# Causal row maxima: two heads of the short tile in one bank, and the maxima turned by one-column matmuls in every group

**Trace summary.** The page is one execution under the profiler, slowest core; times in us unless marked ns, Lnnn a source line. Parts: engine busy times, 40 slices in busy tenths (PEclk is TensorE's granted clock), DMA queues, the critical chain, the costliest instruction groups (busy, mean ns, idle before and its releaser), DMA issues.

```text
span 385.3 us, 7667 instructions; the slowest of 8 cores (383.6 to 385.3 us)
## 1 busy us (share of the span) xinstructions
PE 348.5 (90%) x2815; PEld 235.5 (61%) x2815; DVE 258.5 (67%) x638; ACT 195.2 (51%) x340; POOL 131.2 (34%) x265
## 2 busy tenths in 40 slices
PE   5997889989989989789799899999979997989995
PEld 2555434444444444349698675677756877878995
DVE  5566889879988898108765785675127685498841
ACT  1364035636774656876072449755525544245450
POOL 3144001020643264120331174828704203436450
PEclk9998899999999999999899999999999999999999
DMA  7469996750000000000001997951670000000000
GB/s 227 119 87 126 130 127 72 259 193 3 2 0 2 2 0 3 3 0 4 2 0 37 111 108 112 233 173 50 206 269 1 2 0 3 2 0 1 2 29 27
DMA packets 16458, 26.26 MB, mean 68 GB/s; under 512 B 2650, under 2 KB 11802, under 8 KB 15650
## 3 DMA queue, kind: packets, MB, share of 16 engines
q1 hardware_dynamic: 16246, 25.76, 33.8%
q10 hardware_dynamic: 176, 0.02, 0.0%
HBM read 16.49 MB, written 0.53 MB: 44 GB/s over the span
## 4 chain that ended last, share of the span: by engine, by line
PE 66%; DVE 18%; ACT 7%; issue 5%; POOL 2%; ACTq 0%; POOLq 0%; DVEq 0%
PE banks L829 10%; PE banks L805 8%; PE banks L769 7%; DVE nmx_causal L1077 6%; PE banks L245 5%; PE banks L742 4%; PE banks L1245 4%; PE banks L2221 3%; PE banks L310 3%; PE banks L767 3%; PE banks L759 2%; PE banks L854 2%; PE banks L1917 2%; PE banks L840 2%; PE banks L2266 2%
## 5 line engine op out<-in xcount | busy, mean ns | idle before, releaser
L1077 DVE TENSOR_REDUCE nmx_causal<-banks 64x1 f32<-64x512 f32 (+5 forms) x176 | 88.3, 548 | 9.8 <-PE banks L769 7.8
L953 ACT ACTIVATE probs_causal<-banks 128x640 f32<-128x640 f32 (+3 forms) x84 | 64.8, 798 | 38.3 <-PE banks L805 24.0
L769 PE MATMUL banks<-ks_causal,qs_causal 96*64 96x512 bf16 (+5 forms) x176 | 56.7, 338 | 2.5 <-DVE nmx_causal L1077 1.5
L805 PE MATMUL banks<-qs_causal,ks_causal 97*128 97x256 bf16 (+4 forms) x256 | 41.1, 270 | 2.9 <-ACT probs_causal L953 2.9
L676 POOL TENSOR_SCALAR_AFFINE_SELECT probs_causal<-probs_causal 128x512 f32<-128x512 f32 (+3 forms) x24 | 13.2, 551 | 80.0 <-ACT probs_causal L953 79.9
L829 PE MATMUL banks<-probs_causal,v_causal 128*17 128x256 f32 (+4 forms) x512 | 39.0, 377 | 1.4 <-ACT oT_causal L964 1.2
L805 PEld LDWEIGHTS banks<-qs_causal,ks_causal 97*128 97x128 bf16 (+1 forms) x256 | 22.5, 100 | 13.0 <-ACT probs_causal L953 6.1
L769 PEld LDWEIGHTS banks<-ks_causal,qs_causal 96*128 96x128 bf16 (+1 forms) x176 | 17.4, 100 | 20.6 <-DVE nmx_causal L1077 9.8
L676 POOL TENSOR_SCALAR_AFFINE_SELECT probs_window<-probs_window 128x512 f32<-128x512 f32 (+1 forms) x40 | 21.6, 547 | 16.7 <-ACT probs_window L953 15.0
L1077 DVE TENSOR_REDUCE nmx_window<-banks 128x2 f32<-128x384 f32 x32 | 17.4, 557 | 9.4 <-PE banks L769 9.2
L310 PE MATMUL banks<-identb 128*128 128x512 bf16 x63 | 16.9, 412 | 4.8 <-POOL near L629 4.3
(11 more groups left out here) (284 smaller groups left out, 738.6 us busy)
## 6 DMA issues: line engine op xcount, KB each, us to landing
ks_causal<-parts_causal SPq DMA_DIRECT2D x24, 137.6 KB
fs_weighted<-in_fside SPq DMA_DIRECT2D x4, 616.0 KB, 4.2
raw_ff<-in_L_xattn_w SPq DMA_DIRECT2D x2, 1024.0 KB, 8.0
qs_causal<-parts_causal SPq DMA_DIRECT2D x24, 72.0 KB
qs_window<-parts_window SPq DMA_DIRECT2D x24, 64.0 KB, 4.1
ks_window<-parts_window SPq DMA_DIRECT2D x12, 99.2 KB
xk_causal<-in_x_keys SPq DMA_DIRECT2D x2, 512.0 KB, 5.1
wk_folded<-in_L_xattn_wk SPq DMA_DIRECT2D x1, 1024.0 KB, 6.3
```

The lines of the kernel that those rows point to most:

```text
L769: ins = pe.matmul(bk[0:rows, c:c + m], qs[q][0:KR, h, query:query + rows], ks[q][0:KR, h, key:key + m], start=cover is None, stop=True, sk ...
L805: ins = pe.matmul(banks[0:nk, at + side, o:o + n], ks[q][0:kr, 2 * pair + side, key:key + nk], qs[q][0:kr, 2 * pair + side, q0:q0 + n], st ...
L953: ins = act.activation(dst, src, ACT.Exp, scale=DH ** -0.5)
L1077: dve.tensor_reduce(dst, src, AX.X, ALU.max, negate=True).then_inc(ring.done["v"], 1)
```

**Old kernel.**

| what | value |
|---|---|
| runs | 387.01, 393.45, 405.71 us (median 393.45) |
| profiled execution | 387.02 us, its span 385.3 us on the slowest core (383.6 to 385.3) |
| busy share of the span | TensorE 90%, VectorE 67%, ScalarE 51%, GpSimd 34% |
| first block's reductions (line 1077) | 176, from 38.8 to 151.3 us |
| granted TensorE clock, mean by core | 0.987 to 0.996 |

**Task.**

```python
# x (4, 1024, 256), context (4, 77, 256), 16 heads of 16
def block_0(x, context, ...):
    qkv = (_ln(x, g1, be1) @ w_qkv + b_qkv).reshape(b, t, 3, h, dh)
    q, k_self, v_self = (qkv[:, :, 0], qkv[:, :, 1], qkv[:, :, 2])
    ckv = (context @ w_ckv + b_ckv).reshape(b, s, 2, h, dh)
    k = jnp.concatenate([k_self, ckv[:, :, 0]], axis=1)
    v = jnp.concatenate([v_self, ckv[:, :, 1]], axis=1)
    scores = jnp.einsum('bthd,bshd->bhts', q, k) / jnp.sqrt(jnp.float32(dh))
    i, j = jnp.arange(t)[:, None], jnp.arange(t + s)[None, :]
    scores = jnp.where((j >= t) | (j <= i), scores, -jnp.inf)
    attn = jax.nn.softmax(scores, axis=-1)
    x = x + jnp.einsum('bhts,bshd->bthd', attn, v).reshape(b, t, d)
    hdn = _ln(_ln(x, g2, be2), gf, bf) @ w1 + b1
    return x + (jax.nn.gelu(hdn, approximate=False) @ w2 + b2)
# block 1: linear attention over the context + causal attention in a window of 64
# block 2: attention over the context, scores times a given weight and a mask
# block 3: attention over the context with heads of 64
```

**Change tried.** The maxima of tile 0 (64 rows) are taken for two heads at once: one head's scores go to partitions 0 to 63 of a bank and the next head's to 64 to 127, and narrow pieces of several heads (77, 128 or 205 columns) share a bank side by side, so that one reduction takes them all. The last tile is cut at 512 and 973 rather than at 512 and 845. Jobs for four heads fall from 24 to 17 in chunk 0 (columns to reduce from 8,604 to 7,426) and from 20 to 17 in chunk 1 (8,296 both times). The head takes 4 instead of 6 jobs of the second group. All eight groups use "row" tokens (20 in all) instead of two (6 in all) with "shift" for the other six. Matmul counts and columns of the ring are as before. The window block's jobs are only written in the new form.

```diff
@@ -77,9 +77,26 @@
 Step = namedtuple("Step", "func shots gives masks")
 
 
+Job = namedtuple("Job", "parts count width slot step piece")
+Part = namedtuple("Part", "h base rows query col key width cover")
+
+
 def max_slot(h, i):
 
-    return QH * (FULL if i == 0 else (i - 1) % FULL) + h
+    return QH * (FULL if i == 0 else (i - 1) % FULL) + (h if i else h // 2)
+
+
+def max_base(h, i):
+
+    return 0 if i else WINDOW * (h % 2)
+
+
+def causal_pieces(end, rows):
+
+    cuts = [0] + [end - rows - (end - rows) % BANK] * (end - rows >= BANK) + [end]
+    if end > 2 * BANK:
+        cuts = [0, BANK, end - rows, end]
+    return list(zip(cuts, cuts[1:]))
 
 
 def causal_ring_jobs(c):
@@ -88,20 +105,25 @@
     for i in CHUNKS[c]:
         rows = ROWS[i]
         end = S + BEFORE + AT[i] + rows
-        cuts = list(range(0, end, BANK)) + [end]
-        if cuts[-1] - cuts[-2] < rows:
-            cuts[-2] = end - HALF
-        for piece, (c0, c1) in enumerate(zip(cuts, cuts[1:])):
-            mask = (0, c1 - c0 - rows, rows) if c1 == end else None
-            jobs.append((rows, 1, c1 - c0, i, piece, ((AT[i], 0, c0, c1 - c0, mask),)))
-    return jobs
+        pieces = causal_pieces(end, rows)
+        stacked = 1 if i else 2
+        for piece, (c0, c1) in enumerate(pieces):
+            m = c1 - c0
+            mask = lambda at: (0, at + m - rows, rows) if c1 == end else None
+            count = min(QH // stacked, BANK // m)
+            for at in range(0, QH, stacked * count):
+                heads = range(at, at + stacked * count)
+                parts = tuple(Part(h, max_base(h, i), rows, AT[i], m * n, c0, m, mask(m * n))
+                              for n in range(count) for h in heads[stacked * n:stacked * (n + 1)])
+                jobs.append((at + stacked * count, Job(parts, count, m, max_slot(at, i), 1, piece)))
+    return [job for _, job in sorted(jobs, key=lambda one: one[0])]
 
 
 def window_ring_jobs(c):
     w = P + WINDOW
     tiles = [i for i in CHUNKS[c] if i]
-    return [(P, FULL, w, tiles[0], 0,
-             tuple((AT[i] - WINDOW, w * n, S + AT[i] - WINDOW, w, (0, w * n, w)) for n, i in enumerate(tiles)))]
+    return [Job(tuple(Part(h, 0, P, AT[i] - WINDOW, w * n, S + AT[i] - WINDOW, w, (0, w * n, w))
+                      for n, i in enumerate(tiles)), FULL, w, max_slot(h, tiles[0]), QH, 0) for h in range(QH)]
 
 
 def causal_keys(blk):
@@ -161,7 +183,7 @@
 
 
 FIRST_LEAD, LEAD_STEP = 4, 3
-AT_ONCE = ((0, 0), (0, 1))
+AT_ONCE = tuple((g, q) for g in range(2) for q in range(4))
 AT_ONCE_NEAR = ((0, 0), (0, 1), (0, 2), (0, 3))
 
 
@@ -169,11 +191,10 @@
 
     if (g, q) not in (AT_ONCE if jobs_of is causal_ring_jobs else AT_ONCE_NEAR):
         return [("shift", g, q)]
-    tiles = sorted({i for job in jobs_of(g) for i in range(job[3], job[3] + job[1])})
-    return [("row", g, q, i) for i in tiles]
-
-
-FIRST_JOBS = 6
+    return [("row", g, q, i) for i in CHUNKS[g] if i or jobs_of is causal_ring_jobs]
+
+
+FIRST_JOBS = 4
 
 
 def attention_tokens(jobs_of, steps_of, kinds, lag, lead, settle):
@@ -182,7 +203,7 @@
 
 
     groups = [(c, q) for c in range(len(CHUNKS)) for q in range(NQ)]
-    ring = lambda g, q: [("ring", g, q, h, j) for h in range(QH) for j in range(len(jobs_of(g)))]
+    ring = lambda g, q: [("ring", g, q, j) for j in range(len(jobs_of(g)))]
 
     steps = [(q, kinds * g + kind, s) for g in range(len(CHUNKS)) for kind in reversed(range(kinds)) for q in range(NQ)
              for s in range(len(steps_of(kinds * g + kind)))]
@@ -499,7 +520,7 @@
     shift_at = {tok[1:]: n for n, tok in enumerate(shifts)}
     shift_loaded = [sem("shift_loaded0"), sem("shift_loaded1")]
 
-    shift_dmas = lambda g, q: 0 if rows_of(g, q) else len(tiles_of(kinds * g))
+    shift_dmas = lambda g, q: 0 if rows_of(g, q) else len(tiles_of(kinds * g)) + (0 in tiles_of(kinds * g))
     shift_count = {tok[1:]: 16 * sum(shift_dmas(*other[1:]) for m, other in enumerate(shifts[:n + 1]) if m % 2 == n % 2)
                    for n, tok in enumerate(shifts)}
 
@@ -758,15 +779,14 @@
                 for n, (tokens, wv) in enumerate(terms):
                     ins = pe.matmul(out, tokens, wv, start=n == 0, stop=n == len(terms) - 1)
             elif what == "ring":
-                g_, q, h, j = args
+                g_, q, j = args
                 wait_stacked(g_, q)
-                rows = ring_jobs[g_][j][0]
-                for query, c, key, m, cover in ring_jobs[g_][j][5]:
+                for h, base, rows, query, c, key, m, cover in ring_jobs[g_][j].parts:
                     if cover:
                         m0, to, mn = cover
-                        pe.matmul(bk[0:rows, to:to + mn], identb[0:rows, 0:rows], mask[0:rows, m0:m0 + mn], start=True,
-                                  stop=False, skip_group_check=True)
-                    ins = pe.matmul(bk[0:rows, c:c + m], qs[q][0:KR, h, query:query + rows],
+                        pe.matmul(bk[base:base + rows, to:to + mn], identb[0:rows, 0:rows], mask[0:rows, m0:m0 + mn],
+                                  start=True, stop=False, skip_group_check=True)
+                    ins = pe.matmul(bk[base:base + rows, c:c + m], qs[q][0:KR, h, query:query + rows],
                                     ks[q][0:KR, h, key:key + m], start=cover is None, stop=True, skip_group_check=True)
             elif what == "shift":
                 pe.wait_ge(max_ready, shift_at[tuple(args)] + 1)
@@ -777,8 +797,9 @@
                 if token == rows_of(g_, q)[0]:
                     pe.wait_ge(max_ready, shift_at[g_, q] + 1)
                 for h in range(QH):
-                    slot = max_slot(h, i)
-                    ins = pe.matmul(bk[KR:KR + 1, h * P:h * P + ROWS[i]], nmb[:, q % 2, slot:slot + 1], identb[:, 0:ROWS[i]],
+                    slot, base = max_slot(h, i), max_base(h, i)
+                    ins = pe.matmul(bk[KR:KR + 1, h * P:h * P + ROWS[i]], nmb[:, q % 2, slot:slot + 1],
+                                    identb[:, base:base + ROWS[i]],
                                     start=True, stop=True, skip_group_check=True)
             elif what == "scores":
                 q, c, s, k = args
@@ -858,7 +879,7 @@
 
         return step, None
 
-    slots_of = lambda g_: FULL * QH + (QH if first and g_ == 0 else 0)
+    slots_of = lambda g_: FULL * QH + (QH // 2 if first and g_ == 0 else 0)
 
     def scalar(act):
         def step(token):
@@ -885,8 +906,12 @@
                 q0 = query0(kinds * g_)
                 for i in tiles_of(kinds * g_):
                     slot = max_slot(0, i)
-                    act.dma_start(qs[q][KR:KR + 1, :, q0:q0 + ROWS[i]],
-                                  nmT[slot:slot + QH, q % 2, 0:ROWS[i]]).then_inc(shift_loaded[q % 2], 16)
+                    if i:
+                        act.dma_start(qs[q][KR:KR + 1, :, q0:q0 + ROWS[i]],
+                                      nmT[slot:slot + QH, q % 2]).then_inc(shift_loaded[q % 2], 16)
+                    for b in range(0 if i else 2):
+                        act.dma_start(qs[q][KR:KR + 1, b::2, q0:q0 + ROWS[i]],
+                                      nmT[slot:slot + QH // 2, q % 2, WINDOW * b:WINDOW * (b + 1)])                           .then_inc(shift_loaded[q % 2], 16)
                     q0 += ROWS[i]
             elif what == "row":
                 g_, q, i = args
@@ -1069,13 +1094,12 @@
                 dve.wait_ge(*rest.after(("rest", u, half)))
                 dve.tensor_copy(parts[:, u, 1, cols], whole[:, u, cols]).then_inc(middle.sem, 1)
             elif what == "ring":
-                g_, q, h, j = args
-                rows, n, wd, i0, piece, _ = ring_jobs[g_][j]
-                slot = max_slot(h, i0)
-                dst = nmx[0:rows, q % 2, slot:slot + QH * (n - 1) + 1:QH, piece]
-                src = bk[0:rows, 0:n * wd].rearrange("p (t n) -> p t n", t=n)
+                g_, q, j = args
+                _, n, wd, slot, step, piece = ring_jobs[g_][j]
+                dst = nmx[:, q % 2, slot:slot + step * (n - 1) + 1:step, piece]
+                src = bk[:, 0:n * wd].rearrange("p (t n) -> p t n", t=n)
                 dve.tensor_reduce(dst, src, AX.X, ALU.max, negate=True).then_inc(ring.done["v"], 1)
-                if h == QH - 1 and j == len(ring_jobs[g_]) - 1:
+                if j == len(ring_jobs[g_]) - 1:
                     dve.wait_ge(*ring.emptied(token))
                     n = shift_at[g_, q]
                     if n >= 2:
@@ -1391,7 +1415,7 @@
     for u in range(1, 4):
         head += unit_tokens(u, (0, 1))
     vals = [("vals", blk) for blk in range(KEEP_HALO)]
-    order = tag(0, [("begin",)] + head + [("kept",)] + vals[:EARLY_VALS] + spread(ring0, vals[EARLY_VALS:], 4, 20))
+    order = tag(0, [("begin",)] + head + [("kept",)] + vals[:EARLY_VALS] + spread(ring0, vals[EARLY_VALS:], 3, 15))
     main = tag(0, main0)
     second = main.index((0, "scores", 0, 1, 0, 0))
 
@@ -2447,7 +2471,7 @@
```

(2 more changed lines are left out.)

**Predicted.** The prediction took VectorE and TensorE together to bound the kernel up to about 152 us, VectorE the scarcer; 2.2 + 3.3 + 3 - 1.5 = 7.0 us took 387.0 to 380 us, between 373 and 388.

**Effect.** Slower: a run takes 1.6% more time than it did.

The changed kernel took 392.67 to 396.41 us in four runs (median 394.17), the kernel before 387.01 to 405.71 us beside it (median 390.39). With disturbed runs left out, as in all ratios here, the ratio is 1.016 with a 95% interval of 1.0121 to 1.0199: 1.6% slower. The profiled execution took 393.7 us.

A forecast was written before the change was run, and what follows sets the result against it.

The forecast's parts named there:

- VectorE is the scarcer of the two: Up to about 152 us: of VectorE and TensorE, which hold the kernel together, VectorE was taken as the scarcer.
- 10.5 was predicted: Reductions to row maxima: 5.6 us from 40 fewer calls and 4.9 us from 4,712 fewer columns, 10.5 us of VectorE saved.
- 2.2 us in the head: In the head, where nothing else can run: 2.2 us of saved reductions should show in full.
- 4.8 us behind the head: Behind the head in block 0: gains of 3.3 us and 3 us, less 1.5 us lost to row steps.
- half of the 6.6 us that the next three groups save: Three groups behind the head: reductions save 6.6 us, counted as 3.3 us because TensorE is close behind.
- 3 us from the transfers that go: Block 0: 3 us back of the 7.3 us in which the exponentials waited on late maxima.
- 1.5 us for the added row steps: Block 0: 1.5 us lost to TensorE's row steps where they can't hide.
- a sum over block 0 alone, 7.0 us: Whole kernel: 2.2 + 3.3 + 3 - 1.5 = 7.0 us gained, from 387.0 to 380 us.
- The way to slower that was named: Row copies queue behind exponentials and hold ring banks, giving 397 us; slower by over 2% had a chance of 0.07.

**Why the prediction was wrong.**

The forecast was 380 us, 7 us of gain; measured was 1.6% more than before, about 393.4 us. **The main cause of the slowdown is TensorE's clock, not block 0.** The kernel before has a wait of TensorE for 2.05 us at about 320 us, between blocks 2 and 3, with no fall of the clock behind it. In the changed kernel TensorE stalls for 1.3 to 1.5 us at 250 to 253 us, in block 1, on four of eight cores, for nothing that the profile shows; no core before stalls there. On these four the wait ends 138.9 to 139.1 us after the previous fall of the clock instead of 137.6 to 138.2, and it is followed by 13.7 us at half clock. From the end of that wait a core that loses the clock needs 71.1 us, one that keeps it 65.0. With nine unused matmuls in the wait, which cost nothing, the changed kernel took 386.88 us (ratio 0.9978); the old kernel, merely delayed by 1.9 us ahead of the wait, lost the clock too (ratio 1.0225). That the stall is what moved the wait is read from the traces alone (less the stall it would have ended 137.5 to 137.8 us after the previous fall), and what makes the stall is open.

- **"VectorE is the scarcer of the two", of VectorE and TensorE: right only until the change acts.** The summed durations of the reductions to row maxima fell as forecast, by 10.3 us (176 x 548 ns less 136 x 633 ns; 10.5 was predicted). But their records overlap, so the sum was too large a price: VectorE's busy time in them fell by 7.5 us, from 88.3 to 80.8. And then VectorE waits 14.4 us for TensorE instead of 7.8.
- **2.2 us in the head, ahead of the first scores, where nothing else can run: right in size.** The first row step (the maxima of a tile, turned by one-column matmuls) starts at 49.48 us instead of 51.55 on core 0, 2.1 us earlier. The first exponential starts 2.7 us earlier (52.45 instead of 55.11), with four jobs of the next group in the head instead of six, which the forecast did not count.
- **4.8 us behind the head, half of the 6.6 us that the next three groups save and 3 us from the transfers that go, less 1.5 us for the added row steps: mis-sized.** The last exponential of block 0 starts 3.3 us earlier (165.3 instead of 168.6 on core 0), so beyond the 2.1 us only about 1.2 arrived. The 7.3 us wait of the exponentials for transfers did vanish. But TensorE sets the pace: from 38 us to that last exponential it is busy for 120.0 us on core 0, before and after, and all that was gained is its idle time, 7.3 us instead of 10.6. Turning the maxima takes TensorE 6.5 us instead of 2.9.
- **The step that failed: a sum over block 0 alone, 7.0 us, taken as the change of the whole.** Block 0 and nothing else is worth 0.7%, 2.6 us (ratio 0.9933, interval 0.9908 to 0.9959, with block 3 in its old order and the wait filled). Two terms outside it were missing. The first is the order of block 3: its planner starts from a modelled time that the change shifts by 11.2, ties broke the other way, and TensorE's waits on `vw_folded` grew from 0.2 to 2.9 us; with the old order put back the way from the wait to the end took 62.8 us again instead of 65.0. The second is the clock, 6.1 us. Together: 2.1 + 6.1 - 2.6 = 5.6 us; measured 1.6% of 387.2, 6.2 us (4.7 to 7.7 by the interval). Two early falls of the slowest core, at 34.9 and 41.7 us, are no further cause: the slowest core before had them too, at 35.05 and 41.88.
- **The way to slower that was named, the copies of the row steps by ScalarE on the path, 397 us: not what happened.** With the row steps taken out of six of eight groups again and the new layout kept, with block 3 in its old order and the wait filled, the kernel was slower still (ratio 1.0212): the exponentials waited 5.12 us for a transfer and the clock fell for 13.7 and 10.2 us in block 0. Here the row steps are what makes the layout usable.

What a profile of the kernel before could have told: on core 0 TensorE idles 2.06 us ahead of 320.66 us, and on cores 1 and 3 the clock falls for 3.4 us at 317.0 us, over the last matmuls ahead of that wait, which shrinks to 0.53 us. It cost nothing there, but it was a fall next to a wait. The Trainium skill, page "TensorE: Matmul & The Clock Gate", section "What's actually happening", says that the gate follows how busy the array has lately been and runs on a phase of its own that a kernel's start doesn't reset. The traces agree as far as they go: in one execution, with the same instructions and the same 2.05 us wait, four cores fell and four did not, and the moment of the wait told them apart, 138.9 us and more after the previous fall against 138.2 and less.

**What to carry to other kernels.**

Compare the order of all instructions, not only of the part that was edited: where a program plans its order from modelled times, any change of a count upstream can reorder blocks that the diff never names (here 2.1 us). Read the clock core by core, and find the waits of TensorE that are followed by a fall, or lie next to one: an edit upstream moves them to another moment, here with a stall of 1.3 to 1.5 us that nobody wrote. Filling such a wait with unused matmuls was free here, and the changed kernel took 386.88 us with it. Look at how much idle time the next engine has before counting a gain in full: of 7.5 us of busy time taken off VectorE 2.6 us came through. And take busy time, not the sum of the records, as the price of an engine: the sum said 10.3 us.

**What the hardware showed.**

One wait of 2.05 us, followed by matmuls that keep TensorE busy in every record, was followed by 13.7 us at half clock; the 20 matmuls of 51 columns took 4.32 us instead of 2.32, and 16 of 77 columns 3.53 instead of 1.90. The cost, 6.1 us, is a little under half of the fall. Whether it fell turned on less than 0.8 us in the moment of the wait (138.2 against 138.9 us after the fall before it), and of the same wait 139.3 to 139.6 us after that fall the clock was at half for 3.4 us only. What the chip weighs there was not tried apart. Two heads of 64 rows in the two halves of a bank are reduced in the time of one: 512 columns take 685 ns on 128 rows, and took 675 on 64.
